# Last head pair of an adaLN block: TensorE order of the second half's residual products, the gate's place, and the last hidden remainder

## The edit

- Score tile (0, 0, 1) is issued ahead of the output product of pair 5, and score tile (0, 1, 0) ahead of `keep_x(0)`.
- `keep_x(1)`, `add_attention(1)` and `token_product(LAST - 1, 1)` go from between the earlier score tiles to the end of the scores, around tile (1, 1, 0); the dummy matmuls there go from 3 + 2 to 1.
- The second half's gate is issued one chunk earlier (ahead of chunk 12 instead of 13), and VectorE's two masks of it follow one chunk earlier.
- The remainder of hidden chunk 23, the last, is made by VectorE instead of GpSimd.

```diff
-WARM_TAIL = (3, 2)
+WARM_TAIL = 1
 WARM_HEAD = (11, 3, 2, 2, 4, 3)
...
-POOL_HIDDEN = (7, 11, 15, 19, 23)
+POOL_HIDDEN = (7, 11, 15, 19)
...
             hidden_lo(15)
             hidden_lo(19)
-            hidden_lo(23)
...
-                if j in (13, 14):
-                    mask(1, 0, j - 13)
+                if j in (12, 13):
+                    mask(1, 0, j - 12)
...
             last_scores(0, 0, 0)
+            last_scores(0, 0, 1)
             out_product(LAST - 2)
-            last_scores(0, 0, 1)
             last_scores(0, 0, 2)
             attend(LAST - 1, 1, FRONT)
             last_scores(0, 0, 3)
             attend(LAST - 1, 1, BACK)
+            last_scores(0, 1, 0)
             keep_x(0)
-            last_scores(0, 1, 0)
             last_scores(0, 1, 1)
-            keep_x(1)
             add_attention(0)
             turn_context(LAST - 1)
             last_scores(0, 1, 2)
             last_scores(0, 1, 3)
-            add_attention(1)
             pe.wait_ge(ctx_out, LAST)
             token_product(LAST - 1, 0)
             last_scores(1, 0, 1)
@@
             attend_last(0)
             last_scores(1, 0, 3)
             last_scores(1, 0, 0)
-            token_product(LAST - 1, 1)
             turn_last_context(0)
             last_scores(1, 1, 1)
             last_scores(1, 1, 2)
             residual(0)
             last_scores(1, 1, 3)
-            keep_warm(PV, WARM_TAIL[0])
+            keep_x(1)
+            add_attention(1)
             last_scores(1, 1, 0)
-            keep_warm(PV, WARM_TAIL[1])
+            token_product(LAST - 1, 1)
+            keep_warm(PV, WARM_TAIL)
             turn_rows(1, 0)
             attend_last(1)
...
                 if j == CHUNKS:
                     pe.wait_ge(ln[1]["hi"], 3)
                     pe.wait_ge(ln[1]["lo"], 2)
-                if j == CHUNKS + 1:
                     pe.wait_ge(masked, 4)
                     gate_passes(1, ("hi", "lo"))
```

## The computation

```python
# per batch row: x (512, 128), 16 heads of 64, 32 relative-position buckets
mod = (silu(c) @ wmod).reshape(8, 6, 1, 128)
sa, ca, ga, sb, cb, gb = (mod[:, i] for i in range(6))
ga = sign(ga) * max(|ga|, 0.25); gb = sign(gb) * max(|gb|, 0.25)     # sign(0) = 1
h = layernorm(x) * (1 + ca) + sa
x = x + ga * (softmax(q(h) k(h)^T + rel_emb[bucket]) v(h)) @ Wo
h = layernorm(x) * (1 + cb) + sb
# ffn: top-1 routing over 2 experts by gate_w, the input of an expert masked to its tokens, plus a shared expert
masked = h * one_hot(argmax(softmax(h @ gate_w.T)))
routed = sum over e of relu(masked_e @ w1[e] + b1[e]) @ w2[e] + b2[e]
shared = relu(h @ sw1 + sb1) @ sw2 + sb2
x = x + gb * (routed + shared)
```

## Baseline

| | |
|---|---|
| time, median of 2 runs | 142.53 us (141.93 to 143.13) |
| profiled execution: its own time | 142.01 us |
| its span on the slowest core; all cores | 140.2 us; 138.0 to 140.2 us |
| granted TensorE clock, by core | 0.995 to 1.0 |
| busy: PE, DVE, ACT, POOL | 93%, 80%, 62%, 64% |
| chain that ended last: PE, DVE, DMA, ACT | 69%, 12%, 6%, 4% |

### One profiled run, no edit

One profiled execution on the slowest core, in us unless ns is written; L12 is line 12 of the kernel. 1 busy time (PEld: TensorE's weight loads), 2 busy tenths in 40 slices (PEclk: granted clock), 3 DMA queues, 4 the chain that ended last, 5 costly groups with the idle time before them and its releaser, 6 DMA issues.

```text
span 140.2 us, 4134 instructions; the slowest of 8 cores (138.0 to 140.2 us)
## 1 busy us (share of the span) xinstructions
PE 130.2 (93%) x1482; PEld 79.9 (57%) x1484; DVE 111.9 (80%) x255; ACT 86.5 (62%) x268; POOL 89.7 (64%) x117
## 2 busy tenths in 40 slices
PE   6998988979999999999999999999979989999890
PEld 2243342446466467366456646645759848898880
DVE  2757977997989998998998998997646667988662
ACT  5125466865676667568567766896747553886550
POOL 1507026795689779479878957997999862053130
PEclk9999999999999999999999999999999999999999
DMA  4995799978816797892872487389000000000011
GB/s 112 213 179 174 204 170 207 203 174 182 105 67 137 151 87 176 161 130 29 184 172 38 98 181 122 87 166 201 15 5 0 5 0 0 5 2 2 7 37 37
DMA packets 11925, 14.82 MB, mean 106 GB/s; under 512 B 1472, under 2 KB 8032, under 8 KB 11904
## 3 DMA queue, kind: packets, MB, share of 16 engines
q1 hardware_dynamic: 11616, 14.33, 51.8%
q10 hardware_dynamic: 288, 0.23, 0.8%
HBM read 7.69 MB, written 0.55 MB: 59 GB/s over the span
## 4 chain that ended last, share of the span: by engine, by line
PE 69%; DVE 12%; DMA 6%; ACT 4%; issue 4%; POOL 1%; SPq 1%; POOLq 1%; DVEq 0%; ACTq 0%
PE twin L1389 7%; PE twin L1400 7%; PE twin L1433 5%; PE twin L1255 5%; PE twin L1434 4%; PE twin L1435 4%; PE twin L1371 4%; DMA exp_bias<-bias_scratch 4%; PE twin L1505 2%; PE twin L1300 2%; PE twin L1499 2%; DMA far_scratch<-far_stage 2%; DVE row_max L1013 2%; PE twin L1684 2%; PE twin L1311 2%
## 5 line engine op out<-in xcount | busy, mean ns | idle before, releaser
L584 POOL TENSOR_TENSOR probs_lo<-probs 128x512 f16<-128x512 f32 x55 | 56.8, 1050 | 15.3 <-DVE probs L1023 13.7
L1013 DVE TENSOR_REDUCE row_max<-twin 128x2 f32<-128x1024 f32 x28 | 34.0, 1217 | 1.0 <-PE twin L1371 1.0
L734 ACT ACTIVATE probs<-twin 128x294 f32<-128x294 f32 (+2 forms) x84 | 22.6, 306 | 13.8 <-PE twin L1400 13.5
L1023 DVE TENSOR_TENSOR probs<-twin,exp_bias 128x218 f32<-128x218 f32 (+1 forms) x56 | 23.5, 427 | 6.8 <-ACT twin L736 5.8
L1433 PE MATMUL twin<-v_hi,probs 128*128 128x65 f16 x224 | 23.1, 194 | 0.0
L1434 PE MATMUL twin<-v_lo,probs 128*128 128x64 f16 x224 | 23.1, 193 | 0.0
L1435 PE MATMUL twin<-v_hi,probs_lo 128*128 128x65 f16 x224 | 23.1, 193 | 0.0
L1433 PEld LDWEIGHTS twin<-v_hi,probs 128*128 128x128 bf16 x224 | 20.6, 97 | 4.0 <-issue 1.8
L1389 PE MATMUL twin<-op_a 128*128 128x512 f16 x56 | 21.2, 379 | 1.5 <-DVE probs L1023 0.9
L736 ACT ACTIVATE twin<-twin 128x218 f32<-128x218 f32 (+1 forms) x56 | 22.0, 392 | 0.0
L1434 PEld LDWEIGHTS twin<-v_lo,probs 128*128 128x128 bf16 x224 | 20.5, 99 | 2.2
(11 more groups left out here) (177 smaller groups left out, 313.6 us busy)
## 6 DMA issues: line engine op xcount, KB each, us to landing
op_a<-parts SPq DMA_DIRECT2D x32, 128.0 KB, 2.5
w_raw<-in_w SPq DMA_DIRECT2D x13, 256.0 KB, 4.7
exp_bias<-bias_scratch SPq DMA_DIRECT2D x8, 308.0 KB, 5.9
op_b<-parts SPq DMA_DIRECT2D x16, 128.0 KB, 2.4
x<-in_x SPq DMA_DIRECT2D x1, 256.0 KB, 2.9
w_raw<-in_w SPq DMA_DIRECT2D x2, 128.0 KB, 5.8
op_b<-const_keyrows SPq DMA_DIRECT2D x1, 256.0 KB, 7.7
wmod<-in_wmod SPq DMA_DIRECT2D x1, 256.0 KB, 7.4
```

Of the source, the lines that this page charges most:

```text
L584: pool.tensor_tensor(probs_lo[:, o:o + S], probs[:, o:o + S], probs[:, o:o + S].bitcast(BF16)[:, 1:2 * S:2], ALU.subtract).then_inc(lo_poo ...
L734: outside = act.activation(probs[:, o + a:o + b], st_bank(kt)[:, a:b], ACT.Exp)
L1013: dve.reduce_max(row_max[:, t:t + TPB + 1:TPB], s_twin(n, t)[:, :].rearrange("p (h c) -> p h c", c=S), AXX).then_inc(top_done, 2)
L1023: dve.tensor_tensor(probs[:, o + q0:o + q1], st_bank(kt)[:, q0:q1], exp_bias[:, g2 - c0:g2 - c0 - (q1 - q0):-1], ALU.mult).then_inc(band_d ...
```

## Measured

Change in run time: -0.81%.

The changed kernel takes 140.91 us (median of 23 runs, 140.22 to 142.18) against 142.28 us for the kernel before beside it (22 runs, 141.27 to 143.51). The ratio is 0.9919, 95% interval 0.9894 to 0.9945: by it the changed kernel is 1.15 us shorter, between 0.8 and 1.5. The medians are 1.37 us apart, but the ratio leaves out the executions in which some cores ran longer at a lower granted clock.

A forecast was written before the change was run, and what follows sets the result against it. TensorE nearly always busy, with hand-offs through VectorE and ScalarE right behind it; 0.4 (scores) + 0.4 (feed-forward) + 0.2 (final chain) = 1.0 us, taking 142.53 to about 141.6 us, range 140.8 to 142.6.

The forecast's parts named there:

- Scores to feed-forward: Last pair's scores: moving keep_x and add_attention lets the transposes of pair 6's context start about 0.4 us earlier; gain 0.4 us.
- Swaps of score tiles: Last pair's scores: first swap brings nothing, as the third tile waits 0.78 us for VectorE's band; no size for the second.
- Moving pair 6's product for the second half: Ahead of the last context's transposes: buys nothing, since VectorE's normalisation ends at 111.89, just where TensorE arrives; becomes an idle gap.
- Gate and masks one chunk up: Feed-forward: TensorE's 0.44 us idle wait at 130.15 for the second mask goes; gain 0.4 us.
- Last chunk's remainder on VectorE: Final chain: the last remainder takes VectorE 0.41 us where GpSimd takes 0.61; gain 0.2 us.
- The three products moved to the end of the scores: End of the scores: 1.3 us of products replace four dummy matmuls (about 0.9) during the layer norm chain; should be hidden.
- The forecast's slower side: End of the scores: moved products don't fit, the last score tile comes late, losing more than 1.0 us; ends near 143.2 us.

## Afterwards

### Why the prediction was right

The time fell by 1.15 us (ratio 0.9919, 0.9894 to 0.9945), with 1.0 forecast. What follows counts from the gate-diagonal product, the TensorE product ahead of the last pair's first score tile; the tail is the part from there to the end of the last VectorE addition, and on every core it went from 37.63 to 36.50 us, 1.13 us shorter. The main cause is that three steps on which the rest waits are done earlier, as runs that put each back show: the gate's second mask, for which TensorE waits 0.50 us less; the transposes of pair 6's context, which bring the feed-forward 0.40 forward; and the last chunk's remainder, which ends the tail 0.23 sooner. TensorE's busy time fell too, by 0.9 us of 130.2, about what the four dropped dummy matmuls take (two take 0.43); but the stretch in which they were dropped shows no gain: before it pair 6's product is 0.43 us earlier, behind it the first half's normalised rows are 0.40 earlier. The forecast of about 141.6 us was counted from 142.53, the median of two runs, and 142.53 - 1.0 is 141.5; with more runs the kernel before took 142.28.

1. **Scores to feed-forward: 0.4 us forecast, 0.40 measured.** The prediction said that of the 0.87 us of TensorE work moved away only what VectorE leaves room for would show: the transposes of pair 6's context could move up until VectorE has that context normalised. They did, from 0.5 us behind its end to 0.06 behind it, and the first half's attention, which by way of the context copy, an exponential and its band hangs on them, starts 0.39 us earlier. With the identity product of x for the second half, 0.43 us, put back ahead of the transposes, that attention and the end of the tail both came 0.31 us later; with the same instruction put behind them both were the changed kernel's to 0.01 us. So the main cause in this part is when the transposes start. The 0.44 us addition of the attention for the second half stood where that instruction did no harm, so nothing in these runs speaks for a gain of its own.

2. **Swaps of score tiles: the first put at nothing, the second not priced; nothing measured in the changed kernel.** With both tiles put back the tail was the same within 0.02 us. The reason given for the first was not the right one. The prediction held that the third tile waits for VectorE's band of the first through a queue that the swap doesn't shorten; the tile did move up, by 0.25 us. VectorE's first band ended 2.58 us after the gate-diagonal product in either kernel, and by the code the tile waits for that one alone; the first two bands together took 0.67 us instead of 0.89. Why the tile came earlier stays open. The 0.25 us brought nothing because the attention of pair 6 behind that tile waits for GpSimd's remainders and starts at 3.40 us in both. The second swap is worth 0.08 us only as long as TensorE, not VectorE, is last at the transposes: with x's product back ahead of them and the swaps kept they started at 6.82 us, and at 6.90 in the kernel before, which is why only 0.31 of the 0.40 was lost there. With the swaps undone and the products moved, the whole 0.40 was there.

3. **Moving pair 6's product for the second half: nothing forecast, nothing measured.** Where it stood, ahead of the last pair's first transposes, TensorE is idle 0.35 us after the change, for VectorE's normalisation. With 0.43 us of dummy matmuls there, the tail was unchanged.

4. **Gate and masks one chunk up: 0.4 us forecast, 0.50 measured.** This is the largest of the three and the one that was sized too small. VectorE made the second mask behind the remainders of two chunks, and TensorE waited for it ahead of the second half's first routed chunk. The forecast was read from the idle time that the trace shows ahead of the first routed chunk, 0.44 us, which is counted from the modelled end of the matmul before it. By start times, that chunk came 1.26 us after the one before it (130.15, and 128.89 in this row of the kernel before), and undisturbed chunks follow each other by 0.66: the wait cost 0.60.

```profile
128.89 0.27 PE L1684 MATMUL twin<-hT_hi,w_raw 128*128 128x256 f16 x1
```

   After the change it is 0.76 (128.47 and 129.23), so 0.10 is left of it; the second mask ends at 128.76 + 0.41 = 129.17, just ahead of the chunk. With the gate and masks put back the tail was 0.51 us longer, and the wait was again 0.44 by the trace's count. A slow VectorE remainder ahead of the masks, 0.91 us instead of 0.42, stands in both kernels that have the wait; it ended within 0.03 us of the activation that the next remainder needs, so it hardly held the masks up.

5. **Last chunk's remainder on VectorE: 0.2 us forecast, 0.23 measured.** Put back on GpSimd it made the tail 0.23 us longer: GpSimd's takes 0.61 us where VectorE's takes 0.43, and the hand-offs around it make up the rest. The Trainium skill, page "GPSIMD Engine Reference", section "Engine selection", advises VectorE for elementwise work and puts GpSimd at about twice the time for operations with two inputs. The trace agrees on the direction; for this shape it is 1.4 times.

6. **The three products moved to the end of the scores (x, the attention and pair 6's product, all for the second half): hidden, as forecast.** By the trace the last score tile starts 0.39 us earlier than before (14.76 and 14.37 us into the tail), and the first half's normalised rows are turned 0.47 us after VectorE starts on them, before (115.42 and 115.89) as after (115.00 and 115.47). The forecast's slower side, that they wouldn't fit and the last score tile would come late, did not come about. No run was made without them.

The sum: 0.40 + 0.50 + 0.23 = 1.13 us.

### What to carry to other kernels

When the busiest engine is freed of work ahead of a hand-off, the gain is the room up to the next engine's finish and no more; the same 0.43 us instruction cost 0.31 us on one side of a dependent step and nothing on the other side of it, so look for the start times of the steps that others wait for. Size a wait on TensorE by the start times of the rows around it against the undisturbed period, not by the idle time shown, which begins only at the modelled end of the matmul before (0.44 us shown here, 0.60 by start times). And where whole times scatter by a per cent, time a change from a landmark close ahead of it to the end, on every core.

### What was not expected of the hardware

- A VectorE remainder of 128x256 takes 0.42 us, but the one of chunk 12 took 0.91 in the kernel before, while GpSimd added two SBUF tiles from 127.58 to 128.31. In the changed kernel GpSimd starts that addition 0.43 us ahead of the remainder instead of 0.10, and the remainder took 0.59. Timeline of VectorE and GpSimd, the kernel before, then the same rows after:

```profile
127.68 0.91 DVE L1231 TENSOR_TENSOR probs_lo<-probs 128x256 f16<-128x256 f32 x1 [0.53 <-ACT probs L877]
...
127.58 0.73 POOL L652 TENSOR_TENSOR x<-x,out_rows 128x256 f32<-128x256 f32 x1
```

```profile
127.59 0.59 DVE L1230 TENSOR_TENSOR probs_lo<-probs 128x256 f16<-128x256 f32 x1 [0.86 <-ACT probs L876]
...
127.16 0.73 POOL L652 TENSOR_TENSOR x<-x,out_rows 128x256 f32<-128x256 f32 x1
```

  In both the remainder ends 0.28 to 0.29 us after GpSimd's addition. The Trainium skill, page "SBUF — State Buffer", section "SBUF: two separate sides", has a VectorE operation with two SBUF inputs and a GpSimd operation that reads SBUF share one pair of ports under an exclusive lock, so that the later one blocks. The traces agree that VectorE's operation ends only behind GpSimd's; that it ends 0.28 to 0.29 us behind, and not a whole 0.42, they don't explain, and no run here took the addition away.
- From the gate-diagonal product on, the eight cores of a profiled execution, and the variants with the same tail, repeat each other to 0.01 to 0.04 us, while the part before it varies by 2 us between cores of one execution (98.1 to 100.3 us). So in these profiled executions the spread of the cores comes from ahead of that product; what there makes it wasn't looked into.
